# Score units in pairs, a shorter layer 0, and an order of steps for each engine, in a four-layer transformer on 8 cores

### Which function is being tuned?

```python
# layer 0
q = softmax(xn @ Wq + bq, over the 16 features of a head); k = softmax(xn @ Wk + bk, over time)
ctx = einsum('bnhd,bnhl->bhdl', k, v); y = einsum('bnhd,bhdl->bnhl', q, ctx).reshape(B, T, D)
scale, shift = split(silu(emb) @ emb_W + emb_b)
h = layer_norm(y, sn_g, sn_b) * (1.0 + scale) + shift
x = x + gate_msa * (silu(h) @ out_W + out_b)
# layers 1, 2 (layer 3: rmsnorm, and every product as act_quant(x) @ weight_quant(w).T + b)
h = layernorm(x) * (1.0 + scale_msa) + shift_msa
q, k, v = heads(h @ Wqkv + bqkv)
w = softmax(einsum('bqhc,bkhc->bhqk', q, k) * HD ** -0.5)
x = x + gate_msa * (einsum('bhqk,bkhc->bqhc', w, v) @ Wo + bo)
h = layernorm(x) * (1.0 + scale_mlp) + shift_mlp
x = x + gate_mlp * (gelu(h @ W1 + b1) @ W2 + b2)
```

### What does the change do?

- S: two units of a stream are one step. Their matmuls alternate, unit u in rows 32u to 32u+31 of the array and unit u+1 in the next 32, into banks S and D.
- PV: a unit's product is 8 matmuls in the source with a stationary of 64 columns, in place of 4 with one of 128 columns, and computes only the blocks that are used. Two units share one use of bank Y, and VectorE reads it once, with one reciprocal and one multiply.
- Layer 0: XT's transposes write the tokens in time order, so VectorE's reorder copy is gone; Y0 swaps its operands and comes out by tokens, so the step YB (ScalarE's copy and TensorE's transposes) is gone; K and QT are drained by one instruction, not two. The second modulation of layer 0 is loaded by sequence, with four small broadcasts for each stream.
- norm0 is loaded as one row and spread by a matmul with ones into a bank. Bias rows come in parts: 256 KB for layer 0 first, 384 KB later, and bfc1's rows go into the slot of a weight that is done.
- Modulation rows of layers 0 to 2 lie in partitions 0, 32 and 64, so that a layer's do not wait for the store of the one before. Layer 0's store is issued by SP; all loads are on SP's queue, before and after, many now placed as steps of PREP.
- K comes ahead of Q in layers 1 to 3, and each engine has a merge order of its own.

```diff
-        for u in range(UNITS + 2):
-            steps += [(l, "S", u)] * (u < UNITS) + [(l, "T", u - 1)] * (1 <= u <= UNITS) + [(l, "PV", u - 2)] * (u >= 2)
+        steps += [(l, "S", 0), (l, "T", 0), (l, "S", 1), (l, "T", 1), (l, "PV", 0), (l, "T", 2), (l, "PV", 1), (l, "T", 3), (l, "PV", 2), (l, "PV", 3)]
...
-TURNS_TAKEN = ("0021010001020011012112002121011000122011010121002111020010001100211010100110100101101102110011000100122002000011111212"
...
+TURNS_BY_ENGINE = {
+    "PE": ("0020021021102000221010012100212121010101110211010011000210112200012000100210101100011220101010120210001122101001101002"
...
+STEPS = {engine: schedule(turns) for engine, turns in TURNS_BY_ENGINE.items()}
...
+                sp.dma_start(norm_row, d["norm0"].unsqueeze(0)).then_inc(norm_loaded, 16)
                 sp.dma_start(xs[0][:, :, :], d["x"][0]).then_inc(x_loaded[0], 16)
-                load_shared(flat(mod[0][0][:, 0:2, :]), "norm0", 2 * D, mod_loaded[0][0])
...
-                load_shared(flat(mod[1][0][:, 0:2, :]), "norm0", 2 * D, mod_loaded[0][1])
...
-                load_shared(rows[:, 0:ROW_COLS["bfc1"]], "rows_att", ROW_COLS["bfc1"], rows_loaded)
+                for c in (ROW_COLS["bq0"], ROW_COLS["bv"]):
+                    sp.dma_start(rows[:, c:c + D], d["rows_att"][c:c + D].unsqueeze(0).to_broadcast([P, D])).then_inc(rows0_loaded, 16)
                 load_att(0, 2, att_loaded[0, "v"])
...
+                    if stage == "STORE":
+                        sp.wait_ge(mods_folded, 1)
+                        sp.dma_start(mods[:, 0:2 * MODS], own(mod_rows, 0).rearrange("b h s d -> b (h s d)")).then_inc(mods_stored[0], 16)
...
+                                c, e = divmod(b, 2)
+                                ins = nc.tensor.matmul(o[64 * e:64 * e + 64, c * D + m * P:c * D + (m + 1) * P], q_t[s][:, m, b * T:(b + 1) * T],
+                                                       ctx0[s][:, m, e, c, :], start=True, stop=True)
-                    elif stage == "YB":
...
                     elif stage == "S":
...
                             for e in range(2):
                                 c = (2 * pair + e) * T
-                                ins = nc.tensor.matmul(o[64 * e:64 * e + 64, n * P:(n + 1) * P], q_t[s][r, m, c:c + T],
-                                                       k_heads[s][r, m, :, c:c + T], start=True, stop=True)
+                                for u in (JOINT * i, JOINT * i + 1):
+                                    r = slice(ROWS * u, ROWS * u + ROWS)
+                                    ins = nc.tensor.matmul(bank(s, l, stage, u)[64 * e:64 * e + 64, n * P:(n + 1) * P], q_t[s][r, m, c:c + T],
+                                                           k_heads[s][r, m, :, c:c + T], start=True, stop=True)
...
                     elif stage == "PV":
...
-                            ins = nc.tensor.matmul(o[:, c * 4 * VW:(c + 1) * 4 * VW], probs_t[s][:, i % 2, c * P:(c + 1) * P],
-                                                   v_heads[s][:, 2 * pair:2 * pair + 2, hp, :, :].rearrange("p b e d -> p e b d"), start=True, stop=True)
+                            for e in range(2):
+                                at = (c * JOINT + g) * UH * VW
+                                ins = nc.tensor.matmul(o[64 * e:64 * e + 64, at:at + UH * VW], probs_t[s][:, i % 2, c * P + 64 * e:c * P + 64 * e + 64],
+                                                       flat(v_heads[s][:, 2 * pair + e, m * UNITS + i, :, :]), start=True, stop=True)
...
                     elif stage == "PV":
+                        if i % JOINT == 0:
+                            continue
...
-                        link(nc.vector.reciprocal(sums, o[:, :, :, 0, HD]))
-                        for e in range(2):
-                            r = slice(64 * e, 64 * e + 64)
-                            ins = nc.vector.tensor_tensor(yv[r, :, :, :], o[r, :, :, e, 0:HD], sums[r, :, :].unsqueeze(3).to_broadcast([64, 4, 2, HD]), ALU.mult)
...
+                        link(nc.vector.reciprocal(sums, o[:, :, :, HD]))
+                        yv = y[s][:, :, :].rearrange("p t (m n) -> p (t m) n", m=KT)[:, :, m * JOINT * ROWS:(m + 1) * JOINT * ROWS]
+                        drain(nc.vector.tensor_tensor(yv.rearrange("p c (h d) -> p c h d", d=HD), o[:, :, :, 0:HD],
+                                                      sums.unsqueeze(3).to_broadcast([P, PAIRS * KT, n, HD]), ALU.mult), s, l, stage, i)
```

More of the change, by code:

```diff
@@ L65, in stream_steps @@
     steps = [(0, x, 0) for x in ("LN", "LX", "XT", "K", "Q", "KN", "V", "QN", "KT", "QT")]
-    steps += [(0, "CTX", e) for e in range(2)] + [(0, x, 0) for x in ("Y0", "YB", "LN2", "LX2", "SILU", "XU", "O")]
+    steps += [(0, "CTX", e) for e in range(2)] + [(0, x, 0) for x in ("Y0", "LN2", "LX2", "SILU", "XU", "O")]
     for l in range(1, LAYERS):
@@ L86, in prep_steps @@
 def prep_steps():
-    steps = [(0, "CQ", 0), (0, "E", 0)] + [(1, "E", c) for c in range(4)] + [(2, "WLOAD", 0)] + [(2, "E", c) for c in range(4)]
+    steps = [(0, "NORM", 0), (0, "CQ", 0), (0, "E", 0), (0, "STORE", 0), (0, "ROWS", 0), (1, "LOAD", 0)]
+    steps += [(1, "E", c) for c in range(4)] + [(1, "ROWS", 0), (1, "LOAD", 1), (1, "LOAD", 2)]
+    steps += [(2, "LOAD", 3)] + [(2, "E", c) for c in range(4)] + [(2, "LOAD", 0), (2, "LOAD", 1), (2, "LOAD", 2)]
     steps += [(3, "RAW", 0), (3, "RAW", 1)]
@@ L115, in bank_uses @@
     uses, count, turn = {}, {}, [0] * (STREAMS + 1)
-    for s, l, stage, i in STEPS:
+    for s, l, stage, i in STEPS["PE"]:
         if stage in NO_BANK or (stage == "M2" and i < FT // 2 - 1):
@@ L122, in bank_uses @@
         elif stage == "S":
-            bank = "SD"[i % 2]
+            for u in (JOINT * i, JOINT * i + 1):
+                bank = "SD"[u % JOINT]
+                count[owner, bank] = count.get((owner, bank), 0) + 1
+                uses[s, l, stage, u] = ((owner, bank), count[owner, bank])
+            continue
+        elif stage == "PV" and i % JOINT:
+            uses[s, l, stage, i] = uses[s, l, stage, i - 1]
+            continue
         elif s == PREP:
@@ L193, in build @@
         b1 = {l: cols[:, COLS["b1"] + FT * (l - 1):COLS["b1"] + FT * l] for l in (1, 2)}
-        head_mask = cols[:, COLS["head_mask"]:COLS["head_mask"] + 2]
-        bv_rows = {l: rows[:, l * D:(l + 1) * D] for l in range(LAYERS)}
+        bv_rows = {l: rows[:, ROW_COLS["bv"] + l * D:ROW_COLS["bv"] + (l + 1) * D] for l in range(LAYERS)}
         bq0_rows = rows[:, ROW_COLS["bq0"]:ROW_COLS["bq0"] + D]
-        bfc1_rows = rows[:, ROW_COLS["bfc1"]:ROW_COLS["bfc1"] + FF]
+        bfc1_rows = w_att[1][:, 0:2, :, :].rearrange("p n k d -> p (n k d)")
         squares = sb("squares", [P, 2, P])
@@ L200, in build @@
         ident, head_block = squares[:, 0, :], squares[:, 1, :]
-        bk_masked = {l: sb(f"bk_masked{l}", [P, KT, 2]) for l in range(1, LAYERS)}
-        k_scale = {l: sb(f"k_scale{l}", [P, 2]) for l in range(1, LAYERS)}
+        head_mask = cols[:, COLS["head_mask"]:COLS["head_mask"] + UH]
+        bk_masked = {l: sb(f"bk_masked{l}", [P, KT, UH]) for l in range(1, LAYERS)}
+        k_scale = {l: sb(f"k_scale{l}", [P, UH]) for l in range(1, LAYERS)}
         ones = sb("ones", [P, P])
+        act_warm = sb("act_warm", [P, 1])
+        norm_read = sb("norm_read", [1, 1])
         minus_half = sb("minus_half", [P, TT])
@@ L213, in build @@
         ada_step = sb("ada_step", [BATCH, 2])
[L214 to L217, removed]
+        params = sb("params", [P, max(PARAM_VECS), D])
+        norm_row = params[96:97, 0:2, :].rearrange("p a d -> p (a d)")
+        mod_rows = sb("mod_rows", [P, 2, 4, D])
+        shift_part = sb("shift_part", [P, 2, D])
         xs = [sb(f"xs{s}", [P, TT, D]) for s in R]
@@ L263, in build @@
         raw_loaded = [sem(f"raw_loaded{g}") for g in range(len(QUANT))]
+        mods_folded = sem("mods_folded")
+        seq_mod_loaded = [sem(f"seq_mod_loaded{s}") for s in R]
         mods_stored = [sem(f"mods_stored{l}") for l in range(LAYERS)]
@@ L344, in load_mod, with load_mod0 @@
                     sp.dma_start(flat(mod[s][h][:, :, :]), mods_v[s, l, h].unsqueeze(0).to_broadcast([TL, GB, MODS])).then_inc(mod_loaded[h][s], 16)
+                def load_mod0(s):
+                    for c in range(PAIRS):
+                        for e in range(2):
+                            row = mods_v[s, 0, 1][2 * c + e:2 * c + e + 1, 0:2 * D]
+                            sp.dma_start(seq_mod[s][64 * e:64 * e + 64, c, :, :].rearrange("p m d -> p (m d)"), row.to_broadcast([T, 2 * D])).then_inc(seq_mod_loaded[s], 16)
+                    gates = mods_v[s, 0, 1][:, 2 * D:4 * D].unsqueeze(0).to_broadcast([TL, GB, 2 * D])
+                    sp.dma_start(flat(mod[s][1][:, 2:4, :]), gates).then_inc(mod_loaded[1][s], 16)
@@ L375, in _ @@
-                load_layer(1)
-                for s, l, stage, i in STEPS:
-                    if stage == "E" and l == 0:
-                        for s in R:
```

(83 more changed lines are left out.)

279 lines of the change are left out of this document (148 added, 131 removed).

### What did one profiled run look like?

The page is one execution under the profiler, slowest core; times in us unless marked ns, Lnnn a source line. Parts: engine busy times, 40 slices in busy tenths (PEclk is TensorE's granted clock), DMA queues, the critical chain, the costliest instruction groups (busy, mean ns, idle before and its releaser), DMA issues.

```text
span 303.0 us, 4132 instructions; the slowest of 8 cores (290.4 to 303.0 us)
## 1 busy us (share of the span) xinstructions
PE 253.7 (84%) x1490; PEld 199.3 (66%) x1490; DVE 192.1 (63%) x458; ACT 127.0 (42%) x205; POOL 56.4 (19%) x61
## 2 busy tenths in 40 slices
PE   0489894899999699989999998999797899956674
PEld 0365472448789488878788985788676787742153
DVE  1967673696686772827474428686368668687843
ACT  0531013126763148354952210466583762533241
POOL 6105022137200220202000002443102102102100
PEclk9999997799999999999975557999999565597559
DMA  5999594899500530412300000031002000000001
GB/s 135 184 296 314 182 222 138 175 357 215 209 0 4 155 124 0 158 50 69 141 2 0 0 0 1 12 138 71 0 0 71 1 2 1 0 0 2 17 0 52
DMA packets 6995, 26.51 MB, mean 87 GB/s; under 512 B 1144, under 2 KB 1792, under 8 KB 5640
## 3 DMA queue, kind: packets, MB, share of 16 engines
q1 hardware_dynamic: 6848, 26.00, 29.0%
q0 software_dynamic: 128, 0.26, 0.3%
HBM read 25.47 MB, written 0.79 MB: 87 GB/s over the span
## 4 chain that ended last, share of the span: by engine, by line
PE 54%; DVE 13%; issue 11%; DMA 6%; POOL 6%; ACT 5%; SPq 2%; ACTq 0%; DVEq 0%; POOLq 0%
PE bankY L421 11%; PE bankD L421 9%; PE bankY L556 8%; PE bankS L582 7%; PE bankT L549 5%; DMA w_att<-in_w_att 4%; PE bankS L543 3%; PE bankD L543 3%; PE bankT L421 3%; DMA mods<-mod_rows 2%; POOL rstd L820 2%; DVE xm L851 2%; DVE q_max L859 1%; DVE xm L1076 1%; POOL xm L818 1%
## 5 line engine op out<-in xcount | busy, mean ns | idle before, releaser
L820 POOL TENSOR_TENSOR rstd<-var_eps,minus_half 128x2 f32<-128x2 f32 x16 | 13.9, 870 | 129.7 <-DVE var_eps L949 123.5
L556 PEld LDWEIGHTS bankY<-v_heads,probs_t 128*128 128x128 f32 x192 | 31.8, 251 | 2.3 <-DVE xm L1076 1.6
L556 PE MATMUL bankY<-v_heads,probs_t 128*128 128x68 f32 x192 | 32.6, 331 | 0.6 <-DVE xm L1076 0.5
L582 PE MATMUL bankS<-w,k_heads 128*128 128x256 f32 x128 | 30.3, 382 | 0.0
L720 ACT ACTIVATE probs<-probs 128x512 f32<-128x512 f32 x24 | 15.0, 630 | 31.2 <-DVE probs L1065 30.9
L582 PEld LDWEIGHTS bankS<-w,k_heads 128*128 128x128 f32 x128 | 23.8, 190 | 3.1 <-issue 0.2
L549 PE MATMUL bankT<-squares,probs 128*128 128x128 f32 x96 | 20.1, 347 | 4.6 <-ACT probs_t L726 2.8
L828 POOL TENSOR_TENSOR xs<-xs,mod 128x512 f32<-128x512 f32 x14 | 18.7, 1334 | 23.4 <-DVE xm L863 12.8
L549 PEld LDWEIGHTS bankT<-squares,probs 128*128 128x128 f32 x96 | 14.1, 181 | 9.3 <-issue 5.3
L421 PE MATMUL bankT<-region,silu_t 128*8 128x512 f32 (+1 forms) x36 | 15.2, 549 | 5.3 <-DMA region<-in_w_mod 4.4
L421 PE MATMUL bankY<-w_att,x_t 128*128 128x256 f32 x64 | 15.7, 388 | 2.5 <-issue 1.4
(11 more groups left out here) (193 smaller groups left out, 496.3 us busy)
## 6 DMA issues: line engine op xcount, KB each, us to landing
mod<-mods SPq DMA_DIRECT2D x14, 512.0 KB, 5.1
w<-in_w SPq DMA_DIRECT2D x4, 1024.0 KB, 17.5
region<-in_raw SPq DMA_DIRECT2D x4, 1024.0 KB, 7.2
region<-in_w_mod SPq DMA_DIRECT2D x2, 1536.0 KB, 12.9
w_att<-in_w_att SPq DMA_DIRECT2D x6, 256.0 KB, 11.7
w_att<-in_w_att SPq DMA_DIRECT2D x2, 768.0 KB, 13.8
rows<-in_rows_att SPq DMA_DIRECT2D x1, 640.0 KB, 11.2
xs<-in_x SPq DMA_DIRECT2D x2, 256.0 KB, 5.3
```

The costliest lines, as they stand in the source:

```text
L556: ins = nc.tensor.matmul(o[:, c * 4 * VW:(c + 1) * 4 * VW], probs_t[s][:, i % 2, c * P:(c + 1) * P], v_heads[s][:, 2 * pair:2 * pair + 2, ...
L582: ins = nc.tensor.matmul(banks[s, "S"][:, t * D:(t + 1) * D], hid[s][:, i % 2, j * GT + t * P:j * GT + (t + 1) * P], w2[l][:, f, :], start ...
L820: nc.gpsimd.tensor_tensor(rstd[s][:, :], var_eps[s][:, :], minus_half[:, :], ALU.pow).then_inc(rstd_ready[s], 1)
```

### How long did it take before?

| | us |
|---|---|
| median of 3 runs | 307.27 (306.66 to 308.0) |
| span of the profiled execution, slowest of 8 cores | 303.0 (cores: 290.4 to 303.0) |
| TensorE (PE) busy in it | 253.7 (84%) |
| TensorE weight loads (PEld) | 199.3 (66%) |
| VectorE (DVE) | 192.1 (63%) |
| ScalarE (ACT) | 127.0 (42%) |
| GpSimd (POOL) | 56.4 (19%) |

### What happened to the run time?

Faster: a run takes 7.7% less time than it did.

| | before | after |
|---|---|---|
| median, us | 306.97 (4 runs) | 282.24 (4 runs, 281.86 to 284.49) |
| ratio | 1 | 0.923, 95% interval 0.916 to 0.930 |
| span of the profiled execution, slowest core | 303.0 | 280.3 |
| TensorE busy / idle in it | 253.7 / 49.3 | 231.6 / 48.7 |
| VectorE busy | 192.1 | 180.1 |

What follows compares the result with a forecast made beforehand. Loads were taken to set the pace at the start and TensorE later. The terms -4 -2 -14 +4 -3 -2 summed to -21 us, so 286 us, range 273 to 299.

Steps and rivals of the forecast that it cites:

- -4 for the loads: Start: 896 KB taken from ahead of the first value projection's w_att, 3.9 us at 231 GB/s, counted as 4 us less.
- -2 for layer 0: Layer 0: a set of transposes (YB), its copy and a VectorE reorder go; 2 us less, an estimate.
- -14 for the scores: Score matmuls: a pair's two units in different row strips overlap; half of 24 times 1.36 us is 16, counted as 14.
- +4 for the value product: Value product: twice as many matmuls, half as wide, 1.02 us a unit against 0.87; 24 units give back 3.7 us.
- -3 for VectorE's drain: VectorE behind the value product: some 9 us less work, mostly hidden under TensorE; 3 us counted for the last layer.
- -2 for the orders: Orders by engine: they take away some short waits; 2 us less, a guess.

### Why was the prediction right, and which of its steps were wrong?

The forecast was 286 us (273 to 299), as a sum of -4 for the loads, -2 for layer 0, -14 for the scores, +4 for the value product, -3 for VectorE's drain and -2 for the orders. The kernel went from 307.0 to 282.2 us. The total held, in part by luck: the overlap of the scores and the shorter drain were right in kind, the value product had the wrong sign, and the errors of the terms cancelled.

**Main cause.** About 15 of the 24 us are the attention steps: matmuls that use different parts of TensorE's array now stand next to each other and overlap, in the scores and in the value product, and VectorE drains the product with fewer, larger instructions. With these three undone at once and all else as changed, the kernel took 296.9 us (0.972 of the kernel before, interval 0.963 to 0.981), against 0.923 for the change; the two intervals allow 11 to 18 us. TensorE's busy time in that run was 245.8 us against 231.6, and its idle time 48.3 against 48.7: the gain is time that TensorE no longer spends on this work, and the waits around it did not grow in sum. The parts push the idle time both ways: each of the two overlaps lengthened it by about 2 us in the mean of the eight cores (45.8 us with the scores' undone, 46.3 with the value product's, against 47.9), and the shorter drain took 5 to 6 us of it away (53.7 with the drain undone). That kernel still kept 8.3 us of the scores' saving in TensorE's time and 8.4 of the value product's, so the attention steps as a whole are probably worth more than 15 us.

**Scores, forecast -14.** The mechanism and the size of the busy time were right: two units in different row strips of the array overlap, and the step's share of TensorE's time fell from 29.96 to 15.51 us. That all of it would come off the end was not shown. With the 16 matmuls of one unit issued before the 16 of the other, the step took 6.2 us more of TensorE's time and the kernel 285.2 us, 3 to 4 us more. No run takes the whole overlap away, as neighbouring units in different row strips overlap by themselves where one ends and the other begins: the pair took 1.6 us, not 2.1. The kernel before had that as well wherever its order put two units together. What the full 14.5 us are worth stays an estimate: at the same rate, 3 to 4 us of the kernel for 6.2, it is 7 to 9 us, so the term was probably too large by 5 to 7.

**Value product, forecast +4.** This step had the wrong sign. It took the time of the score matmuls, 1.02 us for 16, for the new, narrower ones, although their halves of the columns alternate as well and their moving operand has 34 columns, not 128; and it priced a unit before at 0.87 us, from a row of two units, where the line's time gives 1.02. A unit fell from 1.02 to 0.65 us, and the product from 32.59 to 17.98 us of TensorE's time. The two halves of the columns overlap when they alternate: ordered half by half, a unit lasted 0.91 in place of 0.66 us and the kernel took 286.7 us. Put alone into the kernel before, the split product made it 4 us faster (0.986, interval 0.982 to 0.991). It took 12.3 us off that product, but TensorE's busy time fell by only 6.0 us and its idle time rose by 3.7. The Trainium skill, TensorE: Matmul & The Clock Gate, Part 3 (Packing small matmuls), says that matmuls whose outputs lie in different column groups pack like those in different row groups; the trace agrees in kind for halves of 64 columns, with the 0.91 and 0.66 us.

**VectorE's drain, forecast -3.** Right in kind, and too small: with 24 reciprocals and 48 multiplies in place of 12 and 12, VectorE needed 10.4 us more and the kernel took 287.6 us, 5 us more than the changed kernel by the medians and 8 by the ratios. In that run TensorE's idle time rose by 5.1 us, so the work was hidden by about half at the most, and not for the most part, as the forecast had it.

**Loads, forecast -4.** The bytes were counted right and the path was wrong. The forecast took the whole time of 896 KB of loads ahead of the first value weights as time of the kernel, since the value projection was seen to wait for them. But TensorE had other work meanwhile and sat idle for only 1.07 us for that load. With all 896 KB back ahead of it, the first scores of layer 1 came 2.3 us later in the mean of the eight cores, and the kernel took 282.6 us, 0.4 us more by the medians and 2 by the ratios (the intervals reach up to 5, so the forecast's 4 is unlikely and not excluded). An earlier start need not be an earlier end.

**Layer 0 and the orders, forecast -2 each.** With the three attention edits undone the kernel was still 8 to 9 us faster than before. That is the loads, layer 0 and the orders together, and also the smaller value matmuls and what is left of the scores' overlap, so layer 0 and the orders may be worth more or less than the 4 us forecast. The start is shorter: the cores reach the first scores of layer 1 at 70.3 us before and 63.9 after, in the mean of the eight. How the rest divides was not isolated. What was shown of the orders is how much hangs on them: with one order for the four computing engines, the mean of their new ones, the kernel took 327.1 us, and with the two streams merged as before 338.6 us, with TensorE idle for 82.7 us in place of 48.7. These orders were fitted to no kernel, so the 45 and 54 us are what a bad order costs, not what the good ones won. That each engine has an order of its own may be needed for the gain; whether one well-made common order would do as well stays open.

### What carries over to other kernels?

Let matmuls that use only a part of the array alternate between parts, row strips or column halves; a cut into twice as many smaller matmuls was a gain here, with neighbours in different halves. Price a term by who waits for it: here half or more of VectorE's 10 us reached the end, and 0.4 to 2 us of the 4 of the loads. After such a change try the order of the steps anew, since here the same steps in a nearby order cost 45 us.

### What did the runs show of the hardware?

- Matmuls in different row strips overlap even when they are not interleaved in the program: the second unit's first matmul started 0.50 us into the first unit, after ten of its sixteen and ahead of the last six, which stand before it in the program; the pair took 1.6 us.
- With the units interleaved, two matmul records of each of two row strips start within 20 ns of one another.
- Matmuls with 64 stationary columns overlap when the two halves of the columns alternate: 16 records took 0.66 us, and 0.91 with the eight of one half ahead of the eight of the other.
- A group's busy time in the list of instructions hides such overlap: banks S and D showed 15.4 us each for the same 15.5 us. The view of one source line, which counts overlapping instructions once, shows it.
